# Adding the row maximum on TensorE, and a finer-grained start, in a two-attention block kernel

### What does this kernel compute?

```python
def cond(x, emb, ...):                       # x: 128 sequences x 32 tokens x 256
    scale, shift = split(emb @ W_emb + b_emb)
    xn = rms_norm(x, g_norm) * (1 + scale) + shift
    q, k, v = heads(xn @ W_qkv)              # 16 heads of 16
    q, k = rms_norm(q, g_q), rms_norm(k, g_k)
    o = softmax(q @ k.T * 0.25) @ v
    return o + o @ W_out

def ffn(r, ...):
    a = causal_attention(rms(r, ln1), Wq, Wk, Wv, Wo)
    mod = 0.1 * tanh(a @ A)
    h = rms(r, ln2)
    gate = silu(h @ W_in.T + mod * (h @ A) @ B)
    return r + (gate * (h @ W_up.T)) @ W_down.T

out = x + ffn(cond(x, cond_2048))
```

### What was edited?

In both softmaxes the maximum is now reduced with its sign turned, and an identity matmul adds it, broadcast along the row, to the scores in PSUM; ScalarE's exponential reads PSUM. The scores of a tile lie in one bank, and both score steps run in two halves with a wait between them; the second scores use all eight combinations of row and column groups. The embedding weights come as two loads (scale, shift) with the condition apart; x is turned, scaled and shifted by tile. The moves of the second values are eight smaller transfers a block. All engines' lists are put in another order, and some steps change engine (both heads copies of block 0 to ScalarE, block 0's and block 1's last x norms and two weight casts to VectorE).

```diff
+        identr = sb("identr", [P, P], F32R)
-        mx, rs, ri = each("mx", [P, TB, H]), each("rs", [P, TB, H]), each("ri", [P, TB, H])
+        mx, rs, ri = each("mx", [P, TB, H], F32R), each("rs", [P, TB, H]), each("ri", [P, TB, H])
...
+        def turned(n, t):
+            bank = X[n] if t == 0 else A[n][:, 1, :]
+            return bank[:, 0:KT * P].rearrange("p (k n) -> p k n", k=KT)
+
+        def scores_of(n, t, second):
+            return (Bk if second else A)[n][:, t, :].rearrange("p (h s) -> p h s", s=S)
...
+                elif name[1:6] == "_less":
+                    t, second = int(name[-1]), name[0] == "b"
+                    after(pe, f"{name[0]}_max{t}", n)
+                    pe.wait_ge(once["masks"], 1)
+                    pe.matmul((Bk if second else A)[n][:, t, :], identr[:, :],
+                              mx[n][:, t, :].unsqueeze(2).to_broadcast([P, H, S]), start=False, stop=True,
+                              skip_group_check=True).then_inc(done[name][n], 1)
...
-                    for t in range(TB):
-                        for b in range(4):
-                            for m in range(KT):
-                                for g in range(2):
-                                    mm = score(b_place, lambda t, m: q2T[n][:, m, t, :],
-                                               lambda t, m: k2p[n][:, m, t].rearrange("p b h s -> p (b h s)"), t, m, b, g, False)
-                    mm.then_inc(done[name][n], 1)
+                    for first in range(2):
+                        if first == 1:
+                            pe.wait_ge(done[name][n], 2 * n + 1)
+                        for b2 in (0, 2):
+                            for i in range(2):
+                                for m in range(KT):
+                                    for t in range(TB):
+                                        g = (first + t) % 2
+                                        b = b2 + (i + t) % 2
+                                        j = 2 * m + (g + b) % 2
+                                        mm = score(Bk[n][32 * j:32 * j + 32, t, b * P:(b + 1) * P], q2T[n][:, m, t, :],
+                                                   k2p[n][:, m, t].rearrange("p b h s -> p (b h s)"), b, g, False)
+                        mm.then_inc(done[name][n], 1)
...
-                    after(act, f"{name[0]}_shift{t}", n)
-                    act.activation(z[n][:, t], z[n][:, t], ACT.Exp).then_inc(done[name][n], 1)
+                    after(act, f"{name[0]}_less{t}", n)
+                    act.activation(z[n][:, t], scores_of(n, t, name[0] == "b"), ACT.Exp).then_inc(done[name][n], 1)
...
-                    dve.tensor_reduce(mg, sc, AX_X, ALU.max).then_inc(maxed[second][t], 1)
-                    wait(dve, maxed[second][t], n)
-                    dve.tensor_tensor(zt.rearrange("p (g c) s -> p g c s", g=g), sc,
-                                      mg.unsqueeze(3).to_broadcast([P, g, H // g, S]), ALU.subtract).then_inc(done[name][n], 1)
+                if name[2:-1] == "max":
+                    after(dve, f"{name[0]}_scores", n, 2)
+                    dve.tensor_reduce(mx[n][:, t, :], scores_of(n, t, second), AX_X, ALU.max, negate=True).then_inc(
+                        done[name][n], 1)
...
-                    dve.tensor_tensor(by_seq(xm[n][:, :, :]), by_seq(by_k(X[n])),
-                                      sc.unsqueeze(3).to_broadcast([P, KT, SEQS, S]), ALU.mult).then_inc(done[name][n], 1)
+                    dve.wait_ge(done["x_turn"][n], TB * n + t + 1)
+                    sc = scaleT[:, :, n * SEQS + 4 * t:n * SEQS + 4 * t + 4]
+                    dve.tensor_tensor(tile_of(xm[n], t), by_seq(turned(n, t)),
+                                      sc.unsqueeze(3).to_broadcast([P, KT, 4, S]), ALU.mult).then_inc(done["x_scale"][n], 1)
```

The start of TensorE's list, and its part around the residual product:

```diff
-    ("emb_shift", 0), ("emb_scale", 0), ("x_turn", 0), ("x_turn", 1), ("a_qk0", 0), ("a_qk1", 0), ("m_mm", 0),
+    ("emb_scale", 0), ("emb_shift", 0), ("x_turn", 0), ("a_qk0", 0), ("a_qk1", 0), ("x_turn", 1), ("a_v", 0),
...
-    ("a_turn1", 1), ("v2_mm", 0), ("a_pv0", 0), ("a_pv1", 0), ("a_scores", 1), ("r_mm", 0), ("a_v", 1), ("r_turn", 0),
-    ("a_pv1", 1), ("a_pv0", 1), ("b_k", 0), ("r_mm", 1), ("b_q", 0), ("b_v0", 0), ("b_scores", 0), ("b_v1", 0),
...
+    ("a_turn0", 1), ("a_turn1", 1), ("a_less1", 0), ("a_less0", 0), ("a_scores", 1), ("a_pv0", 0), ("a_less1", 1),
+    ("a_pv1", 0), ("a_less0", 1), ("r_mm", 0), ("a_pv0", 1), ("a_pv1", 1), ("v2_mm", 0), ("r_mm", 1), ("r_turn", 0),
+    ("b_k", 0), ("b_v0", 0), ("b_q", 0), ("r_turn", 1), ("b_v1", 0), ("b_scores", 0), ("b_k", 1), ("b_less1", 0),
```

### What did one profiled run look like?

How to read it: one execution, slowest core, us unless ns; L and a number is a source line. 1 busy time by engine, 2 the same in 40 slices (tenths; PEclk the granted TensorE clock), 3 DMA queues, 4 the chain that set the end, 5 groups by cost and what they waited for, 6 DMA issues and landing times.

```text
span 105.8 us, 2528 instructions; the slowest of 8 cores (103.5 to 105.8 us)
## 1 busy us (share of the span) xinstructions
PE 85.7 (81%) x1008; PEld 73.9 (70%) x1008; DVE 71.3 (67%) x174; ACT 48.2 (46%) x102; POOL 33.5 (32%) x30
## 2 busy tenths in 40 slices
PE   0390599976828685699996899999999999999990
PEld 0390454625516573599786688899999999999990
DVE  0007896699999998974699998795980724076351
ACT  4025652242999949957808790239040025211100
POOL 3000003140069671044290061004892404431400
PEclk9999999999999999859999999999999999999999
DMA  3979964994002400001301220000240000003002
GB/s 69 250 163 297 305 228 91 370 329 135 6 0 55 149 3 0 0 6 26 122 0 69 70 65 6 0 0 6 100 84 14 6 0 3 0 0 100 5 0 99
DMA packets 6379, 8.56 MB, mean 81 GB/s; under 512 B 512, under 2 KB 4736, under 8 KB 6368
## 3 DMA queue, kind: packets, MB, share of 16 engines
q1 hardware_dynamic: 6368, 8.40, 27.1%
HBM read 7.35 MB, written 1.05 MB: 79 GB/s over the span
## 4 chain that ended last, share of the span: by engine, by line
PE 51%; DVE 28%; DMA 6%; issue 6%; ACT 5%; SPq 2%; DVEq 0%; ACTq 0%
PE b_banks L510 13%; PE gate_up_banks L510 9%; DMA consts<-in_consts 6%; PE down_bank L742 6%; PE x_bank L742 5%; PE a_banks L497 5%; DVE rr L817 3%; DVE nw L814 3%; DVE qk L927 2%; DVE mx L829 2%; DVE kp L400 2%; DVE z L831 2%; PE b_banks L497 2%; PE a_banks L517 2%; ACT z L777 2%
## 5 line engine op out<-in xcount | busy, mean ns | idle before, releaser
L337 POOL TENSOR_TENSOR gl<-gu,gh 128x512 fp32r<-128x512 f32 x7 | 9.0, 1291 | 21.6 <-ACT gh L355 16.0
L346 POOL TENSOR_TENSOR wup_lo<-stage,wup_hi 128x1024 fp32r<-128x1024 f32 x2 | 4.8, 2391 | 14.2 <-ACT wup_hi L355 14.2
L981 DVE SCALAR_TENSOR_TENSOR gu<-th,b_banks 128x512 f32<-128x512 f32 x4 | 2.7, 684 | 6.2 <-PE b_banks L510 6.2
L788 ACT ACTIVATE th<-b_banks 128x512 f32<-128x512 f32 x4 | 2.4, 600 | 8.9 <-PE b_banks L722 8.9
L322 POOL TENSOR_TENSOR z<-z,ri 128x512 f32<-128x512 f32 x4 | 4.1, 1051 | 6.9 <-DVE ri L837 6.9
L318 POOL TENSOR_TENSOR xm<-xm,shiftT 128x512 f32<-128x512 f32 x1 | 1.0, 1047 | 15.6 <-DVE xm L911 15.6
L527 PE MATMUL b_banks<-gu 128*128 128x16 f32 x8 | 2.4, 377 | 4.4 <-DMA th<-in_emb_in 4.4
L806 DVE TENSOR_SCALAR nw<-ssx 128x2 f32<-128x2 f32 x2 | 0.3, 166 | 8.1 <-ACT pT L763 8.1
L840 DVE STREAM_TRANSPOSE pT<-z 128x512 f32<-128x512 f32 x8 | 5.4, 698 | 0.4 <-POOL z L322 0.2
L773 ACT ACTIVATE z<-z 128x512 f32<-128x512 f32 x8 | 4.8, 627 | 0.9 <-DVE z L831 0.9
L527 PEld LDWEIGHTS b_banks<-gu 128*128 128x128 f32 x8 | 2.1, 328 | 4.4 <-DMA th<-in_emb_in 4.4
(11 more groups left out here) (231 smaller groups left out, 326.1 us busy)
## 6 DMA issues: line engine op xcount, KB each, us to landing
stage<-in_w_downT SPq DMA_DIRECT2D x2, 512.0 KB, 4.0
stage<-in_w_upT SPq DMA_DIRECT2D x2, 512.0 KB, 6.8
stage<-in_qka SPq DMA_DIRECT2D x1, 528.0 KB, 8.0
xa<-in_x SPq DMA_DIRECT2D x2, 256.0 KB, 5.8
wqk<-in_w_qkv SPq DMA_DIRECT2D x1, 512.0 KB, 9.3
gu<-in_w_inT SPq DMA_DIRECT2D x1, 512.0 KB, 9.2
th<-in_w_inT SPq DMA_DIRECT2D x1, 512.0 KB, 7.3
kept<-vs SPq DMA_DIRECT2D x2, 256.0 KB, 2.1
```

The lines of the kernel that those rows point to most:

```text
L337: eng.tensor_tensor(gl[:, c % 2], gu[:, c % 2], raw(gh[:, c % 2]), ALU.subtract).then_inc(f_lo[c % 2], 1)
L346: ins = eng.tensor_tensor(lo_ap, st, raw(hi_ap), ALU.subtract)
L788: act.activation(th[:, c % 2].rearrange("p c n -> p (c n)"), Gb[c % 2], ACT.Tanh, scale=0.5).then_inc(f_tanh, 1)
```

### What were the times without the change?

| | |
|---|---|
| time, median of 2 | 108.06 us (107.04 and 109.09) |
| profiled execution | 107.6 us, span 105.8 us on the core shown |
| busy, TensorE / VectorE / ScalarE / GpSimd | 85.7 / 71.3 / 48.2 / 33.5 us |
| last matmul ends | 103.2 us |
| subtract of the maximum, VectorE | 8 of 0.69 us |
| heads copy of one tile, VectorE | 0.41 + 1.21 us |
| heads copy of one tile, ScalarE | 1.94 us |

### What happened to the run time?

Faster: a run takes 2.5% less time than it did.

The changed kernel takes 104.58 us (median of 11 runs, 103.99 to 106.80), the kernel before 107.83 us beside it (10 runs). The ratio is 0.975, 95% interval 0.970 to 0.980; it is taken over fast executions alone, as some executions of either kernel fall into a slower state, while the medians here are over all of them. The kernel is 2.5% faster, inside the predicted range, but the medians show 3.25 us gained of the 4.7 forecast.

What follows compares the result with a forecast made beforehand. TensorE sets the end, hardly pausing from the first second-attention projection (45.86 us) to its last matmul (103.2 us). 1 + 3.5 + 1.6 - 1.4 = 4.7 us off 108.06 gives 103.4 us, range 100.2 to 107.2.

Steps and rivals of the forecast that it cites:

- The middle term: TensorE's stretch behind the start of the second attention's projections: 3.5 us plus 1.6 us for scores, less 1.4 us.
- The start of the second stage: Start of the second attention's projections on TensorE: the front was let keep 1 us of its gain.
- The first projections: First attention's projections on TensorE, beginning at 13.90 us: estimated 1.5 to 2 us less by working by tile.
- its way to lose: Serial heads copies hold first scores (1.9 us), 3.1 us stall on block 0's root, no clock regained: 110 us; slower 0.08.
- The stretch behind it: TensorE behind the second projections' start: 3.5 us from pauses, clock and product, 1.6 us from scores, less 1.4 us.
- pauses, clock and the product: Idle TensorE 1.5 us (50 to 62 us), slow clock 1.7 us, block 1's residual product 1.6 us: 3.5 of 4.8 taken.
- adds and half-way waits: On TensorE, four matmuls adding the maximum, about 0.25 us each, and two half-way waits: 1.4 us lost.
- a stalled reciprocal root: One reciprocal root of 3.26 us, behind most of TensorE's 1.5 us idle time from 50 to 62 us.
- The clock term: TensorE's granted clock of 0.72 from 44 to 50 us costs 1.7 of 6 us; block 1's residual product fills the gap.
- The scores: Second scores over eight groups go from 1.95 towards the first scores' 1.15 us: 1.6 us for two blocks.

### Why the predicted time was near, and where its steps missed

**The main cause.** VectorE no longer subtracts the row maximum, and lists drawn up for that use the freed time. With the subtract alone put back on VectorE the changed kernel took 110.12 us instead of 104.58, more than the whole gain; block 0's second-attention projections began 4.5 us later, while the stretch from these to the modulation was still 2.6 us shorter than in the kernel before. Some of that loss is a slow clock that followed TensorE's waits (block 0's residual product took 3.30 instead of 2.12 us on the pages' cores). With the add alone on TensorE, in the old lists, the kernel took 1.010 times the time before (interval 1.002 to 1.018). So neither half made the gain alone. Together they let block 1's residual product begin 6.4 us sooner (41.47 instead of 47.83 us) without delaying block 0's second-attention projections, and TensorE covers the stretch from these to the modulation in 16.4 instead of 20.2 us (means of the eight cores). The split loads, the smaller moves of the second values and the one-bank layout of the scores were not undone alone, so their share is not known.

**The balance.** The start of the second attention's projections moved by 0.17 us, the stretch behind them lost 3.83 us, and 1.09 us were given back behind the modulation: the last matmul ends 2.91 us earlier. The forecast was 1 us, 3.7 us and nothing. The middle term came out nearly as forecast in part by luck, as its own parts did not.

**The start of the second stage (forecast 1 us earlier) was mis-sized: it moved 0.17 us.** The first projections did begin 1.68 us earlier, as estimated. With block 1's turn put back ahead of them on TensorE they began 2.56 us later again (0.88 later than in the kernel before) and the kernel took 106.09 us, so an early start is worth time. But block 0's two heads copies (the copies of queries and keys into their layout by heads), in series on ScalarE, use up all but 0.26 us of it before the first scores. ScalarE in the changed kernel:

```profile
24.31 0.38 ACT L361 ACTIVATE qT<-a_banks 128x256 f32<-128x256 f32 x1
24.57 1.57 ACT L361 ACTIVATE kp<-a_banks,kmask 128x256 f32<-128x256 f32 x4
26.00 0.42 ACT L361 ACTIVATE qT<-a_banks 128x256 f32<-128x256 f32 x1
26.26 1.62 ACT L361 ACTIVATE kp<-a_banks,kmask 128x256 f32<-128x256 f32 x4
```

That is 3.6 us in a row, where before one tile was copied by VectorE and one by ScalarE in 2.1 us together. The prediction named these copies as its way to lose and still let the front keep a net 1 us. From there to block 0's residual product, where two subtracts are missing, 1.2 us are won back. From that product to the second projections 1.3 us are lost; block 1's product and outputs now stand there.

**The stretch behind it (forecast 3.5 us from pauses, clock and the product, 1.6 us from the scores, less 1.4 us for adds and half-way waits: 3.7 us) measured 3.83 us, by other terms.** A slow clock there and a stalled reciprocal root (3.26 and 3.37 us on two of the cores) were together worth 0.7 us of it: the mean over the cores before was 20.22 us, and a core with neither took 19.52. On such a core, against 16.37 us on a core after, the product is 1.5 us and the scores are two times 0.48, against 0.7 us for three adds. Of the remaining 1.3 us, 0.35 is the wait of block 1's query projection for a residual add behind VectorE's subtract and 0.18 another wait for VectorE. Most of the rest is that the matmuls of the projections follow each other more closely, 10.65 instead of 11.55 us from start to start; the cause of that is open.

**The clock term (1.7 us, for a clock of 0.72 between 44 and 50 us) was read from one core.** On the core of the page the clock fell there; on five of eight cores it did not. On seven of the eight, all but the page's, it was low somewhere between 32 and 38 us, where TensorE waits for VectorE anyway. Core 7 of the kernel before, then core 0:

```profile
44.00:47.00 3.00, 2.83 (x69) 2.68 (x70) 2.71 (x7) 2.67 (x4) 0.22 (x1) 0.59 0.02 5
```

```profile
32.00:38.00 6.00, 4.91 (x98) 4.44 (x106) 5.85 (x11) 5.76 (x12) 5.93 (x3) 0.72 0.27 87
```

Core 7's stretch took 20.49 us, 1.0 more than on the cores without a slow clock or a stall there. Core 0 lost nothing: from the first scores to the residual product it took 9.74 us, as did core 1, whose clock stayed up there, and the other six took the same within 0.01. So a drop costs 1.0 us in one place and nothing in the other.

**The scores (forecast 1.6 us) gave 1.0 in this stretch, and not by the eight groups.** They went from 1.95 to 1.47 us a block, a half-way wait of 0.13 us included (TensorE is busy for 1.34). With four groups at a time they took 1.56 us and the kernel 104.66. The first scores meanwhile slowed from 1.15 to 1.46 us. The four adds of 0.22 us and the two waits come to 1.1 us, against 1.4 forecast.

**Left out of the sum: 1.09 us given back behind the modulation.** Half of it is a wait of about 0.5 us, on every core, for the last step of block 1's modulation on VectorE. That step took 1.15 us, in the kernel before 0.19 on every core and without a wait; it ended together with a GpSimd subtract, which the last section shows. The fourth add of 0.22 us lies behind the modulation too, and the rest was not traced.

### What carries over to other kernels?

Removing work from an engine that is not the longest pays only where the freed time reaches the chain: undo it alone and do it alone, since the two answers here (5.5 us lost with the subtract put back into the changed kernel, nothing gained with it taken out of the kernel before) differ. Read a clock or stall term on all cores, and count it only where the engine that slowed was the one waited for. When a step moves to an idle engine, check what stood in parallel there before; two copies in series can eat an earlier start.

### What did the hardware show that was not expected?

A short VectorE operation can last as long as GpSimd's. In the kernel before, the last step of block 1's root (usually 0.16 us) took 3.26 us from 52.32 us on, to 55.58. GpSimd there:

```profile
52.15 1.05 POOL L357 CAST b<-stage 96x1024 fp32r<-96x1024 f32 x1 [3.22 <-DMA stage<-in_b_rows]
53.16 2.41 POOL L346 TENSOR_TENSOR wdn_lo<-stage,wdn_hi 128x1024 fp32r<-128x1024 f32 x1
```

It ended with GpSimd's second operation, at 55.57 us. One more core shows the same (3.37 us); on the six where GpSimd's cast began as the step ended or later, it took 0.16 us. The changed kernel has the same in its modulation on all eight cores:

```profile
78.71 1.31 POOL L343 TENSOR_TENSOR gl<-gu,gh 128x512 fp32r<-128x512 f32 x1 [5.06 <-ACT gh L361]
...
78.92 1.15 DVE L977 TENSOR_TENSOR mt<-m,mt 128x32 f32<-128x32 f32 x1
```

The step takes 1.15 us instead of the 0.19 us of the same step of block 0, ends with GpSimd's subtract at 80.0 us, and TensorE waits 0.54 us for it. In the kernel before it took 0.19 us in both blocks. The Trainium skill, page "SBUF — State Buffer", section "Who interferes with whom", says that a VectorE instruction with two SBUF inputs contends with a GpSimd instruction that reads SBUF; the two VectorE steps here have two such inputs, the GpSimd operations beside them read SBUF, and the traces agree with it (3.26 and 1.15 us). No run here moved the GpSimd operation away, so this cause is argued, not shown.

TensorE's clock fell after some of TensorE's waits and not after others. It dropped from 2.4 to 1.2 GHz in the run with the subtract put back on VectorE (0.25 us busy of 3, then a clock of 0.50) and in the run with block 1's residual product behind block 0's first second-attention projection (1.24 us busy of 3, then 0.50). On the page's core of the changed kernel it stayed up, though TensorE waited 1.66 us just ahead of the second projections:

```profile
44.00:46.51 2.51, 0.85 (x7) 0.42 (x5) 2.02 (x8) 1.73 (x6) 0.00 (x0) 1.00 0.11 35
```
